# Two transposed blocks per VectorE subtraction in the second stage of a graph kernel

**Trace summary.** How to read it: one execution, slowest core, us unless ns; L and a number is a source line. 1 busy time by engine, 2 the same in 40 slices (tenths; PEclk the granted TensorE clock), 3 DMA queues, 4 the chain that set the end, 5 groups by cost and what they waited for, 6 DMA issues and landing times.

```text
span 869.8 us, 15090 instructions
## 1 busy us (share of the span) xinstructions
PE 836.6 (96%) x4825; PEld 715.1 (82%) x4825; DVE 759.0 (87%) x1040; ACT 629.7 (72%) x999; POOL 72.1 (8%) x73
## 2 busy tenths in 40 slices
PE   4999999999999999999999949999999999999996
PEld 3888888887888888888888828888888888888885
DVE  4999999989988788888878999999999999999921
ACT  4888888866565665656565648888888888888883
POOL 0000000000010000000000010111111111111111
PEclk9999999999999999999999968999999999999998
DMA  9999999994988877787886231111111222111100
GB/s 361 415 415 415 403 398 397 403 376 156 327 282 281 303 276 275 271 309 275 283 299 219 72 126 68 49 61 61 62 62 61 63 75 66 60 60 61 36 12 26
DMA packets 59083, 178.81 MB, mean 206 GB/s; under 512 B 3877, under 2 KB 28871, under 8 KB 50855
## 3 DMA queue, kind: packets, MB, share of 16 engines
q1 hardware_dynamic: 56720, 172.11, 53.7%
q0 software_dynamic: 2128, 6.16, 2.3%
q10 hardware_dynamic: 198, 0.08, 0.0%
HBM read 157.37 MB, written 20.97 MB: 205 GB/s over the span
## 4 chain that ended last, share of the span: by engine, by line
PE 94%; DVE 4%; ACT 1%; DMA 1%; issue 0%; ACTq 0%; POOLq 0%; DVEq 0%
PE ps L477 26%; PE ps L373 20%; PE ps L407 19%; PE ps L501 13%; PE ps L447 12%; DVE work L864 1%; PE ps L432 1%; PE ps L427 1%; DMA t_sb<-in_L_gnn_t 1%; DVE work L807 1%; DVE adjT_low L710 1%; DVE mask L797 1%; PE ps L487 0%; PE ps L390 0%; PE ps L422 0%
## 5 line engine op out<-in xcount | busy, mean ns | idle before, releaser
L477 PE MATMUL ps<-turned,values 128*128 128x256 f32 x1024 | 263.6, 381 | 0.0
L622 ACT ACTIVATE adjT_high<-ps 128x512 fp32r<-128x512 f32 x256 | 152.8, 598 | 119.5 <-PE ps L447 117.8
L710 DVE TENSOR_TENSOR adjT_low<-ps,adjT_high 128x512 fp32r<-128x512 f32 x256 | 170.4, 683 | 39.9 <-ACT adjT_high L622 38.7
L477 PEld LDWEIGHTS ps<-turned,values 128*128 128x128 f32 x1024 | 175.4, 191 | 13.4
L667 ACT ACTIVATE turned<-ps 128x512 f32<-128x512 f32 x256 | 144.8, 592 | 52.5 <-PE ps L501 50.7
L710 DVE TENSOR_TENSOR split_low<-work,split_high 128x1024 fp32r<-128x1024 f32 x128 | 156.6, 1225 | 14.1 <-ACT split_high L550 2.4
L550 ACT ACTIVATE split_high<-work 128x1024 fp32r<-128x1024 f32 x128 | 135.6, 1062 | 33.6 <-PE ps L373 30.8
L447 PEld LDWEIGHTS ps<-ident,work 128*128 128x128 f32 x1024 | 126.7, 140 | 32.8 <-issue 3.7
L447 PE MATMUL ps<-ident,work 128*128 128x128 f32 x1024 | 152.8, 272 | 0.0
L407 PE MATMUL ps<-adjT_high,split_high 128*128 128x512 f32 x256 | 121.5, 475 | 0.6 <-DVE adjT_low L710 0.5
L373 PE MATMUL ps<-split_high,adjT_high 128*128 128x512 f32 x256 | 100.7, 393 | 2.0 <-DVE split_low L710 2.0
(11 more groups left out here) (88 smaller groups left out, 941.7 us busy)
## 6 DMA issues: line engine op xcount, KB each, us to landing
work<-in_adj SPq DMA_DIRECT2D x64, 1024.0 KB, 7.8
work<-in_adj SPq DMA_DIRECT2D x32, 2048.0 KB, 9.1
mask_dram<-mask SPq DMA_DIRECT2D x32, 512.0 KB, 3.3
mask<-mask_dram SPq DMA_DIRECT2D x32, 512.0 KB, 3.3
x_rows<-in_x SPq DMA_DIRECT2D x32, 64.0 KB, 4.3
x_rows<-in_x SPq DMA_DIRECT2D x8, 256.0 KB, 9.0
x_dram<-x_rows POOLq DMA_DIRECT2D x8, 256.0 KB, 2.8
x_rows<-x_dram POOLq DMA_DIRECT2D x16, 128.0 KB, 2.5
```

What stands on the lines that cost most here:

```text
L477: mm = nc.tensor.matmul(ps[:, 4 + slot % 2, :PW], values[:, 2 * k + i, :], turned[:, k % 4, i * PW:(i + 1) * PW], start=(k == 0 and i == 0 ...
L622: nc.scalar.activation(adjT_high[:, k % 4, :], ps[:, k % 4, :], ACT.Copy)\
L710: return nc.vector.tensor_tensor(low, whole, high.bitcast(fp32), ALU.subtract)
```

**Old kernel.**

| what | value |
|---|---|
| time, median of 3 runs | 870.84 us (870.69 to 871.59) |
| span of the profiled execution | 869.8 us |
| TensorE matmuls busy | 836.6 us, 96% of the span |
| VectorE busy | 759.0 us, 87% |
| ScalarE busy | 629.7 us, 72% |
| TensorE busy in 320 to 355 us (second stage) | 35.00 of 35 us, granted clock 1.00 |
| VectorE busy in 320 to 355 us | 29.02 of 35 us |
| ScalarE busy in 320 to 355 us | 21.90 of 35 us |

**Computes.**

```python
x_spec = einsum('nk,nc->kc', adj, x)
coefs  = exp(-evals * max(t, 1e-8))[:, None]
x      = layernorm(x + einsum('nk,kc->nc', adj, coefs * x_spec))
Wh     = x @ W
e      = leaky_relu((Wh @ a[:128])[:, None] + (Wh @ a[128:])[None, :], 0.2)
e      = where((adj > 0) | eye, e, -9e15)
x      = layernorm(x + softmax(e, axis=1) @ Wh)
```

**Patch.** The low half of a block is no longer made for each block by itself. At each even block VectorE waits until the high halves of this block and of the next are there, and makes both low halves in one instruction over two neighbouring PSUM banks (128 x 1024 elements); the semaphore then rises by 2. At odd blocks only the other work of VectorE is left. TensorE's and ScalarE's programs are as before.

```diff
                 for k in range(TILES):
-                    dve.wait_ge(adjT_high_made, g * TILES + k + 1)
-
-                    low_part(adjT_low[:, k % 4, :], ps[:, k % 4, :], adjT_high[:, k % 4, :])\
-                        .then_inc(adjT_low_made, 1)
+                    if k % 2 == 0:
+                        dve.wait_ge(adjT_high_made, g * TILES + k + 2)
+                        two = slice(k % 4, k % 4 + 2)
+                        low_part(adjT_low[:, two, :], ps[:, two, :], adjT_high[:, two, :])\
+                            .then_inc(adjT_low_made, 2)
                     if first and k in (3, 6, 10):
                         filter_bank(5 + (3, 6, 10).index(k))
```

**Outcome.** New time over old: 1.0142, so slower.

| | median | range |
|---|---|---|
| before, same chip | 871.10 us | 870.69 to 871.59 |
| after | 883.19 us | 882.89 to 883.39 |

The ratio is 1.0142 (95% interval 1.0129 to 1.0154): the change costs 12.1 us. The profiled executions span 869.8 and 881.3 us.

What follows compares the result with a forecast made beforehand. TensorE was taken to bound the second stage; stalls of 7 us in six ordinary groups, 3 us in the first and 2 us in the last make 12 us, giving 882 us, range 875 to 889 us.

Steps and rivals of the forecast that it cites:

- Bound by TensorE: Second stage: TensorE sets the time at 1.13 us per block and waits for nobody, so work taken off VectorE is off the path.
- the even block of each pair is released too late: Second stage: the even block of each pair now waits for the odd one, adding latency; TensorE stalls, 12 us in all.
- The size: Second-stage stalls: about 1.2 us in each of six ordinary groups (7 us), 3 us in the first, 2 us in the last.
- some 0.3 us are left: Per pair: TensorE works 2.26 us while ScalarE, VectorE and hand-offs need about 1.9 us; about 2 us were left before.
- masks in neighbouring pairs: Second stage: one 1.24 us mask behind a pair comes 0.2 us late and is survived; masks in neighbouring pairs stall TensorE.
- the layernorm work of blocks 6 to 9: Second stage: this VectorE work, with 0.88 us of statistics alone, does not fit in the time left, so TensorE stalls.
- The gain for VectorE where it is the limit: End of the stage: two subtractions in direct succession already take 1.20 us together, so VectorE gains next to nothing.
- The other side: Two-bank subtraction around 1.0 us: VectorE keeps up, time stays near 870 us; chances given: within 0.2% 0.14, faster 0.06.

**Why the prediction was right.**

**Bound by TensorE: right.** The argument was that in the second stage the chain of waits is TensorE's alone (0.69 us of products and 0.44 us of transposes per block), so that time taken off VectorE buys nothing. After the change VectorE's low halves fell by 14.2 us of busy time (170.4 to 156.2 us), its wait for ScalarE's high halves grew from 38.7 to 58.0 us, and the kernel became 12.1 us slower, 871.1 to 883.19 us.

**The main cause: the even block of each pair is released too late.** One instruction over two blocks raises its semaphore once, at its end. Before, the low half of an even block could start when its own high half was ready and took 0.68 us. Now it waits for the odd block's high half and then 1.22 us, and TensorE, which works three blocks ahead, comes to its product first at some of the pairs. Two runs show it outright. With two instructions in the place of the wide one, behind the same wait and in the same order, but each releasing its own block, the kernel took 873.42 us. With the same two instructions releasing both blocks after the second, it took 884.81 us. So 11.4 us hang on the moment of the release, and the access over two banks is not the cause.

**The size: right in sum, 12 us forecast and 12.1 us measured; the terms less so.** The second stage has eight groups of 32 blocks. Forecast were 1.2 us in each of six ordinary groups (7 us), 3 us in the first and 2 us in the last. By the starts of ScalarE's copy at the end of each group it was 0.96 us (5.8 us), 2.35 us (2.97 us from the stage's own start, which came 0.62 us earlier) and 3.1 us. The ordinary groups were put 1.2 us too high and the last 1.1 us too low; that the two cancel is luck.

**The mis-sized step: "some 0.3 us are left".** The prediction held the 2.26 us that TensorE works from the end of the odd block's transposes to the even block's product against about 1.9 us of ScalarE (0.60 us), VectorE (1.23 us) and hand-offs, and so put the hand-offs at some 0.1 us. In the pair of blocks 12 and 13, which has no other work in its way, they come to 0.19 us: the transposes of block 13 end at 328.18, its high half runs from 328.22 to 328.82, the wide subtraction from 328.92 to 330.15, and the weight load of block 12's product starts at 330.20. What was forgotten is that the wait is on the weight load, ahead of the product: undisturbed, the load of block 11's first product starts at 329.04, while the chain has the product itself start at 329.31, so TensorE wants its operand 0.27 us before the product's turn. Of 2.26 us about 2.0 us remain, and a pair needs all of them (2.02 us here).

Therefore the losses were not only where the prediction put them, at masks in neighbouring pairs and behind the layernorm work of blocks 6 to 9. In the group whose chain was read the latter cost 0.38 of the 0.96 us (0.40 us came back when these four blocks were made one by one). Block 26, behind layernorm steps at blocks 24 and 25 that the prediction did not count, lost another 0.20 us, and block 0, with no other work in its way, 0.11 us (there ScalarE starts 0.11 us after the odd block's transposes, where it was 0.04 us at block 13). Neighbouring masks, on the other side, cost little: behind the mask at block 27 the product of block 28 took 0.76 us instead of 0.69 us, and behind the one at block 29 that of block 30 lost nothing. And with the wide form kept only for the five pairs per group that carry no other work, the ordinary groups still lost 0.19 us each, and the kernel took 875.4 us.

The Trainium skill's page "TensorE: Matmul & The Clock Gate" says in its opening table that TensorE's queue pulls weight loads ahead of the matmuls in flight. The trace agrees: the load at 329.04 starts before the chain has the transposes in front of its product end, at 329.31.

**The gain for VectorE where it is the limit: rightly put near nothing.** Two single subtractions in a row had been seen to take 1.20 us together in the chain of waits. Directly behind the statistics of the layernorm work, two single ones took 1.27 us from the first start to the last end, and the wide one 1.21 us.

**The other side: did not happen.** It rested on a wide subtraction of around 1.0 us. It took 1.22 us, as the first stage's row of the same size (1.23 us) had said. The Trainium skill's page "VectorE: DVE Perf Modes" gives for a float32 `tensor_tensor` add of N elements (N + 151) / 0.96 ns, in the section on the TRN2 errata: 691 ns for 512 elements and, as an estimate by it, 1224 ns for 1024. The trace, with subtractions that have one operand in PSUM, agrees at 1222 ns and lies 1% lower at 683 ns.

**What stays open.** With two instructions released one by one, 2.5 us of the loss were left, nearly all of it in the first and the last group (0.9 and 1.4 us), where VectorE has filters or early scores between the low halves. Whether the wait for the odd block or the order of that work makes up these 2.5 us was not tried.

**What to carry to other kernels.**

Before two operations are merged, ask who waits for the first of them: the merged one releases both at its end, and in a pipeline with a fixed lead that latency comes out of the consumer's lead. Count the lead to the moment when the consumer wants its operand (here the weight load, 0.27 us ahead of the product), not to when its main instruction starts. And time saved on an engine that waits for another one is only waited longer: 14.2 us less work on VectorE went into 19 us more of idle time.

**What the runs showed of the hardware that was not expected.**

- Two VectorE subtractions in a row overlap: each is recorded with 683 ns, but two take 1.27 to 1.29 us from the first start to the last end, so the second starts about 0.6 us after the first. Against that, the wide one's 1.22 us is a gain of only 0.05 to 0.07 us per pair and not of the 0.14 us by the single durations.
- A product whose operand comes late takes 0.96 us in the chain instead of 0.69 us: its weight load no longer overlaps the transposes in front of it. The difference is the 0.27 us by which the load otherwise runs ahead; that this is the cause was read from the trace and not tested. What is lost is counted from the weight load: at block 8 the load waited 0.34 us, and the group lost 0.38 us there.
